# Expert pairs sorted in two passes, quads 0 to 5 apart from quads 6 and 7, in a one-core transformer block

**Profile.** One profiled execution on the slowest core, in us unless ns is written; L12 is line 12 of the kernel. 1 busy time (PEld: TensorE's weight loads), 2 busy tenths in 40 slices (PEclk: granted clock), 3 DMA queues, 4 the chain that ended last, 5 costly groups with the idle time before them and its releaser, 6 DMA issues.

```text
span 239.8 us, 5386 instructions
## 1 busy us (share of the span) xinstructions
PE 212.7 (89%) x1334; PEld 172.9 (72%) x1335; DVE 162.0 (68%) x759; ACT 128.2 (53%) x341; POOL 123.1 (51%) x132
## 2 busy tenths in 40 slices
PE   5999999999999989899969899989979979989910
PEld 2466777777777776468949798878968969968810
DVE  4686899989889858377415556546645645662795
ACT  2578897798794442511136665556546546542200
POOL 0000004777777777777604666757657656774000
PEclk9999999999999999999988999999999999999995
DMA  7999996211111111149334534433433433112998
GB/s 226 411 402 146 216 356 205 74 44 56 60 54 46 60 58 49 51 130 143 88 86 102 156 93 108 117 94 95 110 97 101 110 89 88 55 53 45 346 384 312
DMA packets 26842, 33.06 MB, mean 138 GB/s; under 512 B 4531, under 2 KB 21046, under 8 KB 26694
## 3 DMA queue, kind: packets, MB, share of 16 engines
q1 hardware_dynamic: 18934, 21.16, 31.3%
q0 software_dynamic: 4096, 8.46, 11.1%
q10 hardware_dynamic: 3792, 3.21, 5.0%
HBM read 15.74 MB, written 12.75 MB: 119 GB/s over the span
## 4 chain that ended last, share of the span: by engine, by line
PE 35%; issue 6%; DMA 4%; DVE 4%; POOL 1%; POOLq 1%; DVEq 0%; SPq 0%
PE pZ L1189 8%; PE pQ L1189 7%; PE pKVN L1197 4%; PE pN L1197 4%; PE pKVN L1204 3%; PE pT L1180 2%; PE pT L1183 2%; PE pN L1183 2%; PE pN L1180 2%; DVE X L958 2%; DMA ZB<-results 2%; PE pKV L1209 1%; DMA routed<-ZB,ROWS 1%; DMA results<-Y 1%; DMA XS<-routed 1%
## 5 line engine op out<-in xcount | busy, mean ns | idle before, releaser
L383 POOL DMA_INDIRECT routed<-ZB,ROWS x64 | 61.6, 963 | 57.2 <-DVE ROWS L711 38.7
L400 POOL DMA_INDIRECT results<-Y x64 | 61.3, 957 | 38.4 <-DVE Y L843 23.1
L838 DVE SCALAR_TENSOR_TENSOR Y<-pN,XS,Y 128x128 f32 x40 | 14.0, 351 | 20.0 <-PE pN L1197 13.5
L498 ACT COPY attT<-pT 128x256 f32<-128x256 f32 (+1 forms) x42 | 15.2, 363 | 21.6 <-PE pT L1183 17.0
L838 DVE SCALAR_TENSOR_TENSOR Y<-pKVN,XS,Y 128x128 f32 x40 | 14.0, 350 | 17.4 <-PE pKVN L1197 16.9
L1189 PE MATMUL pZ<-WF,attT 128*128 x80 | 25.6, 402 | 0.0
L1189 PE MATMUL pQ<-WF,attT 128*128 x80 | 25.2, 398 | 0.3 <-ACT attT L498 0.3
L498 ACT COPY attT<-pN 128x256 f32<-128x256 f32 (+1 forms) x41 | 15.1, 367 | 12.2 <-PE pN L1183 11.6
L1197 PEld LDWEIGHTS pKVN<-WF,attT 128*128 128x128 f32 x80 | 15.4, 194 | 2.2
L1180 PE MATMUL pT<-CN,XS 128*128 128x128 f32 x40 | 11.3, 284 | 6.3 <-issue 5.3
L1197 PEld LDWEIGHTS pN<-WF,attT 128*128 128x128 f32 x80 | 15.0, 190 | 2.4 <-issue 0.4
(11 more groups left out here) (192 smaller groups left out, 514.3 us busy)
## 6 DMA issues: line engine op xcount, KB each, us to landing
XS<-routed SPq DMA_DIRECT2D x80, 65.0 KB, 1.9
Y<-pad SPq DMA_DIRECT2D x1, 4160.0 KB, 25.0
WF<-w_ffn SPq DMA_DIRECT2D x1, 3456.0 KB, 14.5
ZB<-results SPq DMA_DIRECT2D x6, 512.0 KB, 6.6
X<-x SPq DMA_DIRECT2D x8, 256.0 KB, 5.1
routed<-pad SPq DMA_DIRECT2D x25, 65.0 KB, 13.1
out<-X ACTq DMA_DIRECT2D x6, 256.0 KB, 5.7
routed<-ZB,ROWS POOLq DMA_INDIRECT x64, 2.3
```

Of the source, the lines that this page charges most:

```text
L383: nc.gpsimd.indirect_dma_start(routed, bass.IndirectOffsetOnAxis(ap=ROWS[:, q, t, k:k + 1], axis=0), Z[:, q, t, k, :], None).then_inc(scat ...
L400: nc.gpsimd.indirect_dma_start(results, bass.IndirectOffsetOnAxis(ap=Y[:, b * YROW + D:b * YROW + D + 1].bitcast(U32), axis=0), Y[:, b * Y ...
L498: nc.scalar.copy(xhT[:, j % 2, a:b, :], pXH[j % 2][:, a:b, :]).then_inc(s_xhT, 1)
L838: nc.vector.scalar_tensor_tensor(part, pY[j % 2], XS[:, j, D + 1:D + 2], part, ALU.mult, ALU.add).then_inc(s_y, 1)
```

**Old kernel.**

| | before |
|---|---|
| median of 3 runs | 242.2 us (240.62 to 243.4) |
| profiled execution: its own time, its span | 241.66 us, 239.8 us |
| TensorE busy (matmuls) | 212.7 us, 89% of the span |
| VectorE, ScalarE, GpSimd busy | 162.0, 128.2, 123.1 us |
| GpSimd's scatters to `routed`, 64 | 963 ns each |
| GpSimd's scatters to `results`, 64 | 957 ns each |
| load of `XS`, 65 KB, issue to landing | 1.9 us (median) |

**Task.**

```python
x = x + attention(layernorm(x))          # linear attention, 16 heads of 8: elu + 1 features
z = layernorm(x)
logits = z @ router_w.T                  # 16 experts
top_vals, top_idx = top_k(logits, 2)     # two experts for each token: 8192 pairs
gates = sigmoid(top_vals)
moe[n] = sum over its two experts e of gate * ((silu(z @ gate_e) * (z @ up_e)) @ down_e)
shared = (silu(z @ sg.T) * (z @ su.T)) @ sd.T      # a shared expert, 256 wide
out = x + moe + shared
```

**Patch.** The scatter region of each expert is divided in two: a pair goes to one of 32 groups, by its expert and by whether its quad is one of 0 to 5 (the first pass) or 6 and 7 (the second). The counts, the pads and the table are made for 32 groups, so there are up to 95 items, run as 96 slots in 6 turns. The first turn's loads wait for the scatters and pads of the first pass alone; those of the second pass are waited for ahead of the second turn's loads. SyncE issues the 16 pads of the first pass, ScalarE the 16 of the second (before, each issued 8). The results of quads 0 to 5 are loaded when the first 48 blocks are scattered, behind the last turn's loads in SyncE's order; their sums and stores stand between the late halves. Five halves of the shared expert run ahead of the turns, one in each of five turns and six behind them. The device that let the first two items load early (`rows_in`, `first_need`) is gone.

```diff
-REGION = TOKENS + P
+PASSES = 2
+GROUPS = PASSES * EXPERTS
+QPASS = 6
+REGION = QPASS * QTOK + P
...
-MAX_ITEMS = BLOCKS + EXPERTS - 1
+BPASS = QPASS * QUAD * TOP_K
+MAX_ITEMS = BLOCKS + GROUPS - 1
...
-AHEAD = 7
+AHEAD = 5
...
-FIRST = 2
-DONE_FIRST = 16
-DUE = {3: (0,), 2: (1,), 1: (2, 3)}
+FIRST = 4
+DONE_AT_ONCE = 4
+DUE = {6: (0,), 5: (1,), 4: (2,), 3: (3,), 2: (4,), 1: (5,)}
...
-            for g in range(EXPERTS + 1):
+            for g in range(GROUPS + 1):
...
-            for at in values(sp, pad_at[0:1, 0:EXPERTS // 2], EXPERTS * REGION):
-                sp.dma_start(routed[bass.ds(at, P), :], pad[:, 0, :]).then_inc(t_pads, 16)
+            for at in values(sp, pad_at[0:1, 0:EXPERTS], GROUPS * REGION):
+                sp.dma_start(routed[bass.ds(at, P), :], pad[:, 0, :]).then_inc(t_pads[0], 16)
...
-            sp.wait_ge(t_first, 4)
-            need = nc.values_load_multi_w_load_instructions(first_need[0:1, :], engines=(sp.engine,), min_val=1,
-                                                            max_val=2)[1]
-            sp.wait_ge(scat[0], 16 * QUAD * TOP_K * NQ // 2)
-            sp.wait_ge(scat[1], 16 * QUAD * TOP_K * (NQ // 2 - 1))
+            sp.wait_ge(scat[0], 16 * QUAD * TOP_K * QPASS)
+            sp.wait_ge(t_pads[0], 16 * EXPERTS)
             sp.wait_ge(t_table, 2)
-            at = values(sp, table[0:1, T_ROW, 0:FIRST], EXPERTS * REGION)
-            for j in range(FIRST):
-                sp.wait_ge(rows_in, need[j])
-                sp.dma_start(XS[:, j, :], routed[bass.ds(at[j], P), :]).then_inc(xs[j], 16)
-            at += values(sp, table[0:1, T_ROW, FIRST:BODY], EXPERTS * REGION)
-            sp.wait_ge(t_pads, 16 * EXPERTS)
-            sp.wait_ge(scat_last, 16 * QUAD * TOP_K)
-            for j in range(FIRST, BODY):
-                sp.dma_start(XS[:, j, :], routed[bass.ds(at[j], P), :]).then_inc(xs[j], 16)
+            for a, b in ((0, FIRST), (FIRST, BODY)):
+                at = values(sp, table[0:1, T_ROW, a:b], GROUPS * REGION)
+                for j in range(a, b):
+                    sp.dma_start(XS[:, j, :], routed[bass.ds(at[j - a], P), :]).then_inc(xs[j], 16)
+
+            sp.wait_ge(scat[1], 16 * QUAD * TOP_K * (NQ - QPASS))
+            sp.wait_ge(t_pads[1], 16 * EXPERTS)
             with sp.Fori(1, TURNS) as it:
                 load(it, rows(it))
 
-
-            for s_ in ysc:
-                sp.wait_ge(s_, 16 * BLOCKS // 4)
-
-            for q in range(WHOLE):
+            def results_of(q):
                 sp.dma_start(YL[:, q, :].rearrange("p (b f) -> p b f", b=SPQ), res_v[q]).then_inc(yl[q], 16)
+
+            for s_ in ysc[0]:
+                sp.wait_ge(s_, 16 * BPASS // 4)
+            for q in range(QPASS):
+                results_of(q)
+            for s_ in ysc[1]:
+                sp.wait_ge(s_, 16 * (BLOCKS - BPASS) // 4)
...
-                    for at in values(act, pad_at[0:1, EXPERTS // 2:], EXPERTS * REGION):
-                        act.dma_start(routed[bass.ds(at, P), :], pad[:, 0, :]).then_inc(t_pads, 16)
+                    for at in values(act, pad_at[0:1, EXPERTS:GROUPS], GROUPS * REGION):
+                        act.dma_start(routed[bass.ds(at, P), :], pad[:, 0, :]).then_inc(t_pads[1], 16)
...
+            def store(q):
+                act.wait_ge(c_out, q + 1)
+                act.dma_start(out_v[q], quad(X1, q).rearrange("p (b f) -> p b f", b=SPQ)).then_inc(s_out, 16)
+
             for i in range(AFTER, HALVES):
                 shared(i)
-
-
-            for q in range(WHOLE):
-                act.wait_ge(c_out, q + 1)
-                act.dma_start(out_v[q], quad(X1, q).rearrange("p (b f) -> p b f", b=SPQ)).then_inc(s_out, 16)
+                for q in DUE.get(HALVES - i + 1, ()):
+                    store(q)
+            store(QPASS - 1)
...
-                    nc.vector.tensor_tensor(chosen_all[:, :, :], chosen_all[:, :, :], chosen[:, :, :], ALU.add).then_inc(c_cha, 1)
+                    so_far = chosen_all[:, :, of_pass(q), :]
+                    nc.vector.tensor_tensor(so_far, so_far, chosen[:, :, :], ALU.add).then_inc(c_cha, 1)
...
                 for q in DUE.get(HALVES - i, ()):
                     total(q)
-            total(4)
-            total(5)
             shared_add(HALVES - 1)
```

More of the change, by code:

```diff
@@ L56 @@
 C_BASE = C_IOTA + EXPERTS
-C_SLOT = C_BASE + EXPERTS
+C_SLOT = C_BASE + GROUPS
 C_CUM = C_SLOT + 1
[L59 to L63, removed]
+C_STRICT = C_CUM + GROUPS
+C_ONE = C_STRICT + GROUPS
+C_BLOCK = C_ONE + GROUPS
+C_NEXT = C_BLOCK + BLOCKS
+C_ALL = C_NEXT + GROUPS
 W_Q, W_KV, W_O, W_R = 0, D, 3 * D, 4 * D
@@ L101, in sem @@
             return ctx.enter_context(nc.semaphore(name))
-        routed = nc.dram_tensor("routed", ((EXPERTS + 1) * REGION, ROW), F32, kind="Internal").ap()
+        routed = nc.dram_tensor("routed", ((GROUPS + 1) * REGION, ROW), F32, kind="Internal").ap()
         results = nc.dram_tensor("results", (PAIRS, D), F32, kind="Internal").ap()
@@ L155, in preln_block @@
         chosen = sb("chosen", [P, QUAD, EXPERTS], BF16)
-        chosen_all = sb("chosen_all", [P, QUAD, EXPERTS], BF16)
+        chosen_all = sb("chosen_all", [P, QUAD, PASSES, EXPERTS], BF16)
         slot = sb("slot", [P, QUAD, EXPERTS])
@@ L163, in preln_block @@
         pad = sb("pad", [P, PAD_ROWS, ROW])
[L164 to L175, removed]
+        pad_at = sb("pad_at", [1, GROUPS], I32)
+        cnt_e = sb("cnt_e", [GROUPS, P])
+        ends_a = sb("ends_a", [GROUPS, 2, P], I32)
+        ends_b = sb("ends_b", [GROUPS, 2, P], I32)
+        top_b = sb("top_b", [GROUPS, P])
+        split = sb("split", [GROUPS, P])
+        before = sb("before", [P, GROUPS])
+        before_v = sb("before_v", [P, 2, GROUPS])
+        before_w = sb("before_w", [P, GROUPS])
         item = sb("item", [P, 3])
@@ L260, in preln_block @@
         c_ge, c_g1, c_pay = sem("c_ge"), sem("c_g1"), sem("c_pay")
-        scat, scat_last = [sem("scat0"), sem("scat1")], sem("scat_last")
-        rows_in = sem("rows_in")
+        scat = [sem(f"scat{p}") for p in range(PASSES)]
         t_cnt, t_cnts, t_end, t_int, t_shift, t_split = (sem("t_cnt"), sem("t_cnts"), sem("t_end"), sem("t_int"),
@@ L265, in preln_block @@
         t_cum, t_v, t_tab, t_row, t_table = sem("t_cum"), sem("t_v"), sem("t_tab"), sem("t_row"), sem("t_table")
-        t_pad, t_still, t_pads, t_zero = sem("t_pad"), sem("t_still"), sem("t_pads"), sem("t_zero")
-        t_first = sem("t_first")
+        t_pad, t_still, t_zero = sem("t_pad"), sem("t_still"), sem("t_zero")
+        t_pads = [sem(f"t_pads{p}") for p in range(PASSES)]
         xs = [sem(f"xs{j}") for j in range(BODY)]
-        ysc = [sem(f"ysc{j}") for j in range(4)]
+        ysc = [[sem(f"ysc{p}_{j}") for j in range(4)] for p in range(PASSES)]
         s_T, s_xhT, s_gu, s_silu, s_h = sem("s_T"), sem("s_xhT"), sem("s_gu"), sem("s_silu"), sem("s_h")
@@ L289, in tiles, with of_pass @@
             return range(q * QUAD, (q + 1) * QUAD)
+        def of_pass(q):
+            return q // QPASS
         def wait_apart(eng, semaphore, count):
@@ L327, in _ @@
             sp.dma_start(Y[:, BLOCKS * YROW:], pad[:, 0, :]).then_inc(t_zero, 16)
-            sp.wait_ge(t_still, 16 * (EXPERTS + 1))
+            sp.wait_ge(t_still, 16 * (GROUPS + 1))
             sp.wait_ge(t_pad, 2)
-            for at in values(sp, pad_at[0:1, 0:EXPERTS // 2], EXPERTS * REGION):
-                sp.dma_start(routed[bass.ds(at, P), :], pad[:, 0, :]).then_inc(t_pads, 16)
+            for at in values(sp, pad_at[0:1, 0:EXPERTS], GROUPS * REGION):
+                sp.dma_start(routed[bass.ds(at, P), :], pad[:, 0, :]).then_inc(t_pads[0], 16)
             def rows(it):
-                return values(sp, table[0:1, T_ROW, bass.ds(it * BODY, BODY)], EXPERTS * REGION)
+                return values(sp, table[0:1, T_ROW, bass.ds(it * BODY, BODY)], GROUPS * REGION)
             def load(it, at):
@@ L375, in _ @@
         def _(pool):
-            pool.sem_inc(rows_in, 1)
             for q in range(NQ):
@@ L384, in _ @@
                             routed, bass.IndirectOffsetOnAxis(ap=ROWS[:, q, t, k:k + 1], axis=0),
-                            Z[:, q, t, k, :], None).then_inc(scat[q % 2] if q < NQ - 1 else scat_last, 16)
+                            Z[:, q, t, k, :], None).then_inc(scat[q // QPASS], 16)
             pool.wait_ge(t_table, 2)
             need = []
[L390 to L396, removed]
             for b in range(BLOCKS):
                 if b == 0 or b - 1 in LAST:
-                    wait_apart(pool, s_acc, need[sum(a < b for a in LAST)])
+                    k = sum(a < b for a in LAST)
+                    if k == len(need):
+                        need += nc.values_load_multi_w_load_instructions(
+                            done[0:1, k:k + DONE_AT_ONCE], engines=(pool.engine,), min_val=1, max_val=ITEMS)[1]
+                    wait_apart(pool, s_acc, need[k])
                 nc.gpsimd.indirect_dma_start(
```

(63 more changed lines are left out.)

**Effect.** The edit cost 9.9% of the run time.

The changed kernel takes 265.24 us (median of 10 runs, 264.72 to 266.16), the kernel before 241.91 us beside it (239.81 to 244.27): the ratio is 1.0985, 95% interval 1.0944 to 1.1026, so it is 23.3 us slower by the medians. Ratios and intervals here compare fast executions alone, so a ratio is not quite the quotient of the medians beside it. The execution that was profiled took 267.48 us with a span of 265.2 us, 2.2 us more than the median and the longest of all on record, so its rows add up to more than the medians differ by.

What follows compares the result with a forecast made beforehand. TensorE was taken to bound the kernel from the first expert item to the late halves. 242.2 + 18.8 (turn) + 2 (start) + 0 (tail) = 263 us; forecast 262.5 us, between 255 and 268, slower 0.95.

Steps and rivals of the forecast that it cites:

- the sixth turn: 32 groups need 95 items, so six turns replace five: plus 18.8 us, all on the path, slots run whether filled or not.
- the start of the items: Before the first turn: it waits for 32 pads in place of 16, first item near 125 against 122; plus 2 us.
- The landing: Before the first turn: the last pads of the first pass were to land near 121 to 125 us.
- The price of 4.0 us of all engines for eight pads: Pads at the start: eight on one queue take all 16 DMA engines 4.0 us, so thirty-two need 16 us.
- The start near 115 us: First turn: needing only quads 0 to 5, the table and two early halves less would allow a start near 115.
- The tail: From first late half to last sum: six quads' sums hidden, one late half more (about 2.6 us); 0 us in all.
- The way to the other side: Pads land by 110, first turn near 112.5 (10 us gained), tail 8.2 us shorter: 242.8 us; faster by over 1% 0.02.

**Why the prediction was right, and which of its terms was too small.**

The main cause of the slower time is the sixth turn. Sorting into 32 groups in place of 16 raises the slots that must be run from 80 to 96, and a turn of 16 slots costs its full time whether its slots are filled or empty. The kernel before, run with 96 slots and nothing else of the change but one early half fewer, took 260.07 us against 242.08 us: plus 18.0 of the 23.3 us. The prediction said 18.8 us from the distance of two turns' heads, and the trace after shows 18.7 us for the turn. This step was right, and it makes most of the time.

The second cause is the start of the items, and here the prediction erred in size. It took plus 2 us, from pads that would land near 121 to 125 us and a first item near 125, where it set 122 for the kernel before; these two dates differ by 3 us, and it does not say why it took 2. In the profiled execution of the changed kernel the last pad of the first pass landed at 127.3 us, the first item's matmul came at 129.8 and the second turn 8.4 us later than before; but that execution was 2.2 us longer than the median, which leaves about 6 us. Another kernel gives the same size: with the first pass's pads issued from two queues and those of the second pass put one by one between the second turn's loads, it took 258.53 us, 6.7 us less than the changed kernel, and its second turn began 0.7 us sooner than that of the kernel before. So the start costs about 6.0 us, not 2.

The mechanism of this step was right: the pads set the start. The landing was not far off either. In the kernel that differs from the changed one only in the place of the early sums and their loads and stores, the last pad landed at 123.5 us and the first item came at 126.0, about as forecast, and still the second turn began 4.9 us later than before. So the larger part of the error is what a start at that time costs. One part of that is TensorE's clock, of which the prediction says nothing: with no matmul from 121 to 129.8 us the granted clock stood at 0.50, and the first 6.2 us of items ran at 0.58, where before the first 5.8 us ran at 0.71. As an estimate from these rows, 6.2 us at 0.58 lose 2.6 us of work at full clock and 5.8 us at 0.71 lose 1.7 us, so the clock makes about 1 us of the delay; the rest is the later first item. Why the pads landed at 127.3 us in one profile and at 123.5 in another is open. The scatters of the last two quads moved at the same time as the pads (20.9% of the stretch from 102 to 122 us, where the two pad queues had 37.1% and 37.8%), but no run moved them. The price of 4.0 us of all engines for eight pads is read too simply: it is the time of their packets, which overlaps that of others.

The start near 115 us that the prediction named as possible, and did not count on, did not come even with the second pass's pads out of the way: the first pass's 16 pads landed at 116.2 us, so the first item came at 119.1 and the second turn at 137.2, against 137.9 before. Waiting for the scatters of six quads in place of eight gained less than 1 us, because the pads, which in this kernel are placed from counts taken after all eight quads, then end the wait.

The tail was put at 0 us and gave back about 1.7 us (22.8 us from the first late half to the end, 24.5 before). The mechanism was as foretold: one late half more, one quad's sum beside each of the six halves, the sums of the last four halves at the end. With the sums put back behind the late halves the stretch to the last sum grew from 20.3 to 24.3 us, and the time to 267.94 us. So the place of the sums is worth 4.0 us of the tail, and the extra late half takes 2.6 us of it (24.3 us with six late halves and the sums behind, 21.7 us before with five).

Together: 18.7 for the turn, 6.0 for the start, 1.7 off the tail, 23.0 us, of 23.3 measured. The forecast came within 3 us of the measured time partly by luck: its start was about 4 us too short and its tail 1.7 us too long. The way to the other side, with pads landed by 110 us and 8.2 us off the tail, failed at both conditions.

**What to carry to other kernels.**

Where sorted groups are cut into fixed blocks and the loop runs a fixed number of slots, more groups mean more slots in the worst case; price them by the distance of two turns in the chain of waits before counting what an earlier start or a hidden end may bring. Filler writes that a load must wait for (the zero rows here) are to be priced together with all other traffic of that stretch. Moving them in one batch, ahead of the next turn's loads or beside the first turn's, mostly moved the wait here (0.5 and 2.6 us less); spread one by one between loads that no engine was waiting for, they cost nothing that shows at the second turn (6.7 us less). A long pause of TensorE cost more than its length here, since the work behind it began at the lower clock, by the estimate above about 1 us more than in the kernel before.

**What the runs showed of the hardware.**

Issuing a pad of 65 KB does not always take the same time: 8 took SyncE 4.04 us before (0.50 us each), 16 took 10.03 us after (0.63 us each), with one that held SyncE for 1.09 us. What slows it is open: where ScalarE issued 16 behind the early halves, beside SyncE's loads, they took 7.89 us (0.49 us each).

ScalarE did nothing else while it issued its 16 pads, for 9.4 us. VectorE then waited for ScalarE's next activation, and TensorE waited 3.48 us for VectorE, ahead of the longer wait that the pads made:

```profile
117.19 1.47 PE L1006 MATMUL pKVN<-WF,ek 128*128 128x128 f32 x8 [3.48 <-DVE ek L850]
```

A 65 KB load of rows that lands in 1.9 us (median) otherwise took 6.72 us in the run in which ScalarE issued 16 pads beside it.

After 9.5 us without a matmul TensorE's granted clock was 0.58 over 6.2 us of nearly full work and 1.00 after that; after a pause of 7.5 us, in the run whose second turn waited for pads, it was 0.57 over 7 us. A shorter pause did not spare it: in the kernel whose first item came at 119.1 us, after 4.15 us of waiting, and whose second item waited 1.00 us more, the clock was 0.56 in the 6 us from 121 us on:

```profile
121.00:127.00 6.00, 6.00 (x23) 4.91 (x23) 1.49 (x6) 2.88 (x10) 0.00 (x0) 0.56 0.54 123
```
